# Cross attention of a six-layer decoder: scores as three products of split queries and keys, turned groups in a new order with a wait of their own

### Which function is being tuned?

```python
def _L0_xattn_ref(hidden_states, cond, ...):
    ...
    qx = _fp8_linear_pertensor(ln_out, wqx, wqx_scale, qx_in_scale).reshape(b, s, g, hpg, d)
    qx = _ln(qx, qxln_w, qxln_b)
    kvx = jnp.einsum('bsi,oi->bso', cond, w_kv_x)
    kx, vx = jnp.split(kvx, 2, axis=-1)
    kx = _ln(kx.reshape(b, sc, g, d), kxln_w, kxln_b)
    vx = vx.reshape(b, sc, g, d)
    xout = _gqa(qx, kx, vx).reshape(b, s, nh * d)       # softmax(q k / sqrt(d)) v, float32
    cat = jnp.concatenate([core, xout], axis=-1)
    catq = _div_clamp_fp8(cat, proj_smooth)
    return jnp.einsum('bsi,oi->bso', catq, wproj) * (proj_in_scale * proj_w_scale)
```

### What was edited?

In the cross part alone, the turned queries and keys are split in a high and a low part of the type float32r. ScalarE writes the turned group in float32 (`raw`), waits for that write, and copies it to the high part; VectorE subtracts the high part from `raw` in the place of `raw`. The score of a head becomes three products (high by high, low by high, high by low), 376 columns wide (one column of zeros is added), where it was one float32 matmul of 375 columns. The six groups are turned in another order and into other banks: queries 0, keys 0, keys 1, queries 1, keys 2, keys 3. ScalarE takes the first three ahead of exponentials 0 and 1, as before, and the other three behind them; VectorE makes the first three low parts ahead of the first maximum and the others behind the probabilities of head 1. Scores of head t wait for the groups that they need (`TURNED_FOR`), and the first turning of probabilities waits for all six, as its bank held keys 3. The self part keeps its order, its banks and its float32 scores.

```diff
--- before.py
+++ after.py
@@ -568,14 +568,17 @@
 
     NEXT_AT = {t: t - 1 for t in range(1, 1 + LU)}
 
-    KG = [[0, 1, 2, 3]] if own else [[0], [1], [2], [3]]
-    TG = 2 + len(KG)
-    TBANK = [2, 3, 4] if own else [6, 7, 5, 3, 2, 4]
+    TURNS = [("q", 0), ("q", 1), ("k", 0)] if own else [("q", 0), ("k", 0), ("k", 1), ("q", 1), ("k", 2), ("k", 3)]
+    TG = len(TURNS)
+    KH = GR if own else 1
+    TBANK = [2, 3, 4] if own else [6, 2, 3, 7, 4, 5]
+    SOON = TG if own else 3
+    TURNED_FOR = [TG] * NS if own else [2, 3, 5, 5, 6, 6, 6, 6]
     Y_BANK = 5 if own else 6
     NV = len(kinds)
     NQ = min(NV, 2)
     names = ("xq_landed", "xq_ready", "xv_landed", "xv_ready", "ctx_landed", "ctx_high", "ctx_low", "unit_in_psum", "stat", "centre", "vareps",
-             "rooted", "normed", "v_ready", "turned_in_psum", "turned_ready", "scores_in_psum", "minus_max", "exp_done",
+             "rooted", "normed", "v_ready", "turned_in_psum", "turned_raw", "turned_high", "padded", "turned_ready", "scores_in_psum", "minus_max", "exp_done",
              "inverse", "probs_ready", "probsT_in_psum", "probsT_ready", "cat_in_psum", "cat_scaled", "cat_clipped",
              "cat_exponent", "cat_magic", "cat_shifted", "cat_rounded", "y_in_psum", "x_done", "x_landed",
              "piece_scaled", "piece_high", "piece_low_dve", "piece_low_pool")
@@ -595,8 +598,14 @@
         qn = sb("qn", [S, H, P])
         kn = sb("kn", [KN, KT, GR, P])
         v = sb("v", [KN, KT, GR * P])
-        qT = sb("qT", [P, H, S])
-        kT = sb("kT", [P, GR, NK])
+        if own:
+            qT = [sb("qT", [P, H, S])]
+            kT = [sb("kT", [P, GR, NK])]
+        else:
+            qT_raw, qT_low = raw_and_low(k, ctx, "cross_qT", [P, H, S])
+            kT_raw, kT_low = raw_and_low(k, ctx, "cross_kT", [P, GR, NK + 1])
+            qT = [sb("qT", [P, H, S], F32R), qT_low]
+            kT = [sb("kT", [P, GR, NK + 1], F32R), kT_low]
         carry = sb("carry", [1, 1])
         neg_max = sb("neg_max", [S, H])
         total = sb("total", [S, H])
@@ -828,19 +837,23 @@
 
             def turn(b):
 
-                for g in range(2):
-                    pe.wait_ge(s["normed"], LU * b + g + 1)
-                    if not own:
-                        wait(pe, s["cat_scaled"], 2 * b)
-                    for h in range(4):
-                        mm = pe.transpose(ps[TBANK[g]][:, h * S:(h + 1) * S], qn[:, 4 * g + h, :], k.ident[0:S, 0:S])
-                    mm.then_inc(s["turned_in_psum"], 1)
-                pe.wait_ge(s["normed"], LU * b + LU)
-                for n, groups in enumerate(KG):
-                    for i, g in enumerate(groups):
-                        for j in range(KT):
-                            at = (i * KT + j) * KN
-                            mm = pe.transpose(ps[TBANK[2 + n]][:, at:at + KN], kn[:, j, g, :], k.ident[0:KN, 0:KN])
+                if own:
+                    pe.wait_ge(s["normed"], LU * b + 1)
+                else:
+                    pe.wait_ge(s["normed"], LU * b + LU)
+                    wait(pe, s["cat_scaled"], 2 * b)
+                for n, (kind, g) in enumerate(TURNS):
+                    if own and n:
+                        pe.wait_ge(s["normed"], LU * b + n + 1)
+                    if kind == "q":
+                        for h in range(4):
+                            mm = pe.transpose(ps[TBANK[n]][:, h * S:(h + 1) * S], qn[:, 4 * g + h, :], k.ident[0:S, 0:S])
+                    else:
+                        for i in range(KH):
+                            for j in range(KT):
+                                at = (i * KT + j) * KN
+                                mm = pe.transpose(ps[TBANK[n]][:, at:at + KN], kn[:, j, KH * g + i, :],
+                                                  k.ident[0:KN, 0:KN])
                     mm.then_inc(s["turned_in_psum"], 1)
 
             def project_out(b):
@@ -853,14 +866,17 @@
                 mm.then_inc(s["y_in_psum"], 1)
 
             def scores(b, t):
-                if t == 0:
-                    pe.wait_ge(s["turned_ready"], TG * b + TG)
+                if t == 0 and not own:
+                    pe.wait_ge(s["padded"], 2)
+                if t == 0 or TURNED_FOR[t] > TURNED_FOR[t - 1]:
+                    pe.wait_ge(s["turned_ready"], TG * b + TURNED_FOR[t])
                 if t >= 3:
                     pe.wait_ge(s["exp_done"], NS * b + t - 2)
                 for i in range(HS):
                     h = HS * t + i
-                    mm = pe.matmul(score_bank(t)[0:S, i * NK:(i + 1) * NK], qT[:, h, :], kT[:, h // 2, :],
-                                   start=True, stop=True)
+                    wide = kT[0].shape[2]
+                    mm = product(pe, score_bank(t)[0:S, i * wide:(i + 1) * wide], [part[:, h, :] for part in qT],
+                                 [part[:, h // 2, :] for part in kT], True, True)
                 mm.then_inc(s["scores_in_psum"], 1)
 
             def turn_probs(b, t):
@@ -869,6 +885,8 @@
                     if t == 0:
                         wait(pe, s["x_done"], b - 1)
                 else:
+                    if t == 0:
+                        pe.wait_ge(s["turned_ready"], TG * b + TG)
                     wait(pe, s["probsT_ready"], NS * b + min(t, NS - 2))
                 for i in range(HS):
                     for j in range(KT):
@@ -964,17 +982,23 @@
                     wait(act, s["cat_in_psum"], 2 * b)
                 act.activation(v[:, j, :], unit_bank(LU + j)[0:KN, :], ACT.Copy).then_inc(s["v_ready"], 1)
 
-            def take_turned(b):
-                for n in range(TG):
+            def take_turned(b, which):
+                for n in which:
                     act.wait_ge(s["turned_in_psum"], TG * b + n + 1)
-                    if n < 2:
-                        out = qT[:, 4 * n:4 * n + 4, :].rearrange("p h t -> p (h t)")
-                        at = ln_q
+                    kind, g = TURNS[n]
+                    if kind == "q":
+                        at, rows = ln_q, slice(4 * g, 4 * g + 4)
+                        raw, high = (qT[0], None) if own else (qT_raw, qT[0])
                     else:
-                        out = kT[:, KG[n - 2][0]:KG[n - 2][-1] + 1, :].rearrange("p g t -> p (g t)")
-                        at = ln_k
+                        at, rows = ln_k, slice(KH * g, KH * g + KH)
+                        raw, high = (kT[0], None) if own else (kT_raw, kT[0])
+                    each = S if kind == "q" else NK
+                    out = raw[:, rows, 0:each].rearrange("p h t -> p (h t)")
                     act.activation(out, ps[TBANK[n]][:, 0:out.shape[1]], ACT.Identity, scale=head_ln[:, at:at + 1],
-                                   bias=head_ln[:, at + 1:at + 2]).then_inc(s["turned_ready"], 1)
+                                   bias=head_ln[:, at + 1:at + 2]).then_inc(s["turned_ready" if own else "turned_raw"], 1)
+                    if not own:
+                        act.wait_ge(s["turned_raw"], TG * b + n + 1)
+                        act.activation(high[:, rows, 0:each], raw[:, rows, 0:each], ACT.Copy).then_inc(s["turned_high"], 1)
 
             def exponential(b, t):
                 act.wait_ge(s["minus_max"], NS * b + t + 1)
@@ -1007,10 +1031,11 @@
                 if not own:
                     take_values(b, 0)
                     take_values(b, 1)
-                take_turned(b)
+                take_turned(b, range(SOON))
                 take_values(b, KT - 1)
                 exponential(b, 0)
                 exponential(b, 1)
+                take_turned(b, range(SOON, TG))
                 if one_more:
                     if own:
                         cast_for_values(b + 1, base)
@@ -1032,6 +1057,9 @@
                     high_pieces(act, 1, QS)
                     high_pieces(act, 1, KS)
             act.preload_act_table(ACT.Exp)
+            if not own:
+                for part in kT:
+                    act.activation(part[:, :, NK], k.eps[:, 0:GR], ACT.Copy, scale=0.0).then_inc(s["padded"], 1)
             cast(0)
             high_pieces(act, 0, QS)
             if not own:
@@ -1079,6 +1107,16 @@
                                   score_bank(t)[0:S, 0:HS * NK].rearrange("p (h n) -> p h n", h=HS), AX.X, ALU.max,
                                   negate=True).then_inc(s["minus_max"], 1)
 
+            def turned_low(b, which):
+                for n in which:
+                    kind, g = TURNS[n]
+                    rows = slice(4 * g, 4 * g + 4) if kind == "q" else slice(KH * g, KH * g + KH)
+                    raw, high, low = (qT_raw, qT[0], qT_low) if kind == "q" else (kT_raw, kT[0], kT_low)
+                    dve.wait_ge(s["turned_high"], TG * b + n + 1)
+                    each = S if kind == "q" else NK
+                    dve.tensor_tensor(low[:, rows, 0:each], raw[:, rows, 0:each], high[:, rows, 0:each].bitcast(F32), ALU.subtract)\
+                        .then_inc(s["turned_ready"], 1)
+
```

(3 more changed lines are left out.)

### What did one profiled run look like?

The page is one execution under the profiler, slowest core; times in us unless marked ns, Lnnn a source line. Parts: engine busy times, 40 slices in busy tenths (PEclk is TensorE's granted clock), DMA queues, the critical chain, the costliest instruction groups (busy, mean ns, idle before and its releaser), DMA issues. The chain is left out here.

```text
span 3963.8 us, 54607 instructions
## 1 busy us (share of the span) xinstructions
PE 3510.5 (89%) x18156; PEld 2776.5 (70%) x18156; DVE 2440.0 (62%) x6456; ACT 1662.1 (42%) x3718; POOL 981.5 (25%) x1013
## 2 busy tenths in 40 slices
PE   6883997997899999999999969999499979997999
PEld 4552786786677777777777747888377756665887
DVE  4885886786566666666666666997555542226433
ACT  4553545444334343443434334886233433332222
POOL 2563544543322222332222212001321200000000
PEclk9886998998899999999999979999789989998999
DMA  5003001002000000110000027998500023333000
GB/s 184 14 14 104 0 0 43 22 0 82 18 19 26 19 26 19 61 47 19 26 19 26 9 91 269 404 401 311 177 1 1 1 70 111 103 109 103 18 9 19
DMA packets 98430, 296.86 MB, mean 75 GB/s; under 512 B 25616, under 2 KB 25616, under 8 KB 93024
## 3 DMA queue, kind: packets, MB, share of 16 engines
q1 hardware_dynamic: 91872, 276.46, 19.8%
q0 software_dynamic: 6400, 18.36, 1.5%
HBM read 252.57 MB, written 42.21 MB: 74 GB/s over the span
## 5 line engine op out<-in xcount | busy, mean ns | idle before, releaser
L40 PE MATMUL bank<-cross_w,cross_ctx_part 128*125 128x512 f32 x1536 | 520.6, 420 | 31.8 <-DVE cross_qn L1072 21.9
L40 PEld LDWEIGHTS bank<-cross_w,cross_ctx_part 128*125 128x125 f32 x1536 | 284.2, 188 | 124.5 <-DVE cross_qn L1072 29.1
L40 PE MATMUL bank<-w_low,cross_ctx_part 128*125 128x512 f32 x768 | 304.8, 397 | 0.0
L985 ACT ACTIVATE cross_prob<-bank,cross_neg_max 112x375 f32<-112x375 f32 x256 | 147.5, 576 | 307.0 <-DVE cross_neg_max L1078 307.0
L40 PE MATMUL bank<-moe_wt,moe_zT 128*128 128x448 f32 x1176 | 267.6, 377 | 2.1 <-DVE moe_zT L1624 1.5
L40 PE MATMUL bank<-self_w,self_xq 128*112 128x512 f32 x512 | 216.1, 422 | 52.8 <-DVE w_low L675 30.8
L1078 DVE TENSOR_REDUCE cross_neg_max<-bank 112x1 f32<-112x375 f32 x256 | 132.9, 529 | 206.0 <-PE bank L862 203.3
L1619 DVE TENSOR_TENSOR moe_wt<-moe_raw,moe_wt 128x1792 fp32r<-128x1792 f32 (+1 forms) x111 | 233.0, 2108 | 20.4 <-ACT moe_wt L1526 19.4
L40 PEld LDWEIGHTS bank<-moe_wt,moe_zT 128*128 128x128 f32 x1176 | 217.6, 192 | 18.5 <-issue 1.7
L40 PE MATMUL bank<-mlp_zT,mlp_signs 128*128 128x448 f32 x1024 | 220.9, 368 | 4.7 <-DVE mlp_zT L2233 4.7
L1526 ACT ACTIVATE moe_wt<-moe_raw 128x1792 fp32r<-128x1792 f32 (+1 forms) x111 | 196.9, 1776 | 46.3 <-DMA moe_raw<-in_moe_w 37.9
(11 more groups left out here) (402 smaller groups left out, 8429.1 us busy)
## 6 DMA issues: line engine op xcount, KB each, us to landing
moe_raw<-in_moe_w SPq DMA_DIRECT2D x74, 896.0 KB, 8.2
moe_raw<-in_moe_w SPq DMA_DIRECT2D x37, 1024.0 KB, 8.6
stream<-in_L1f SPq DMA_DIRECT2D x32, 768.0 KB, 4.3
cross_ctx_raw<-in_ctxT SPq DMA_DIRECT2D x32, 750.0 KB, 4.1
wide_ctxT<-in_ctxT SPq DMA_DIRECT2D x16, 750.0 KB, 12.6
wide_ctx_rows<-in_ctx SPq DMA_DIRECT2D x16, 750.0 KB
expert_rows<-a_zeros SPq DMA_DIRECT2D x1, 8960.0 KB, 26.8
moe_zrow<-expert_rows SPq DMA_DIRECT2D x35, 256.0 KB, 8.3
```

The lines of the kernel that those rows point to most:

```text
L40: mm = pe.matmul(out, a, b, start=first and n == 0, stop=last and n == len(pairs) - 1)
L985: op = act.activation(prob[:, t % SLOTS, i, :], score_bank(t)[0:S, i * NK:(i + 1) * NK], ACT.Exp, bias=neg_max[:, h:h + 1], accum_out=tota ...
```

### How long did it take before?

| | before |
|---|---|
| time, median of 3 | 3959.64 us (3954.25 to 3960.07) |
| the profiled execution, its own time | 3965.55 us |
| its span | 3963.8 us |
| TensorE matmul busy (PE) | 3510.5 us, 89% |
| TensorE weight load busy (PEld) | 2776.5 us, 70% |
| VectorE busy (DVE) | 2440.0 us, 62% |
| ScalarE busy (ACT) | 1662.1 us, 42% |
| GpSimd busy (POOL) | 981.5 us, 25% |
| score matmuls of the cross part | from 1024.7 to 2298.5 us of the span |

### Faster or slower?

Run time went up by 2.4%.

| | before | after |
|---|---|---|
| time, median | 3959.86 us (3954.25 to 3968.2, 4 runs) | 4058.22 us (4051.24 to 4059.81, 4 runs) |
| ratio, 95% interval | | 1.0242 (1.0227 to 1.0258) |
| span of the profiled execution | 3963.8 us | 4056.7 us |
| an ordinary cross step (start to start of the low part of the next context) | 39.87 us | 42.58 us |

The kernel became 98 us slower by the medians. The two profiled spans lie 92.9 us apart, and 90.3 us of it between the first and the last split of a context (1028.8 to 2249.4 us before, 1026.4 to 2337.4 us after). In an ordinary step 2.71 us were added.

The account below looks back on a forecast made before the run. The prediction took TensorE, busy for 292.84 of 300 us, to bound the cross part. A 3.3 us stop less about 0.2 us was summed to +3.2 us per step, times 32 about +102 us: 4060 us, range 4005 to 4105.

Parts of the forecast that it names:

- the place counts, and not the average load: Cross part: ScalarE and VectorE have idle time on average, but not between exponential 1 and the next context's split.
- The cost of a late group: ScalarE, between exponential 1 and the context's split: turning, added copy and write wait make some 1.25 us, three about 3.8 us.
- The slack of 0.5 us: Chain from the context's split to the copy of probabilities 0, needed by the turning: only about 0.5 us to spare.
- The net sum: Cross part: added stop less the gain of shorter scores gives +3.2 us per step, times 32 about +102 us.
- a stop of TensorE of 3.3 us a step: Cross step: with one projection of 1.9 us to put between, TensorE stops for about 3.3 us.
- 0.2 us given back by shorter scores: Cross step: of the shorter scores only those behind TensorE's stop still help, about 0.2 us.
- the waits of score 2 and of the first turning for their late groups: TensorE in a cross step: these waits fall inside its stop of about 3.3 us.
- 32 steps of the same size: Cross part: TensorE's time per step counts 32 times over, so +3.2 us per step makes about +102 us.
- What the shorter scores are worth: Cross scores on TensorE: 0.11 us less each, 0.9 us per step, 28 us in all; 3932 us if projections hid the groups.

### Why the prediction came out as it did

Forecast were 4060 us, in a range of 4005 to 4105 us; measured were 4058.2 us.

**The main cause.** The change is slower by 98 us, because an ordinary step of the cross part grew by 2.71 us, and there are 32 steps. Three of the six turned groups moved on ScalarE from ahead of the exponential of head 0 to a place between the exponential of head 1 and the split of the next context (ScalarE's copy of its high part), and each got a second instruction; they hold ScalarE there for 3.45 us. Behind that copy stand the low part of the context on VectorE, an addition, the maximum and the exponential of head 2 and the copy of the first turned probabilities, which TensorE needs before it can go on. With those three groups left out of all steps but the first, the kernel took 3951.9 us instead of 4058.2 us, and a step 39.37 us instead of 42.58 us. With the same instructions put ahead of the exponential of head 0 it took 4001.2 us.

**That the place counts, and not the average load: held.** ScalarE is 42 to 43% busy over the span before and after. The chain has to be read in the step's own order. The new order alone, with float32 scores as before, already cost 36 us (3995.9 us against 3959.7 us).

**The cost of a late group: somewhat too high.** The prediction put 1.25 us on a group, 3.8 us on three. Measured were 3.45 us: the two instructions of queries 1 (the second group of queries) start 1.24 us ahead of the next group's, those of the two key groups 1.11 and 1.10 us ahead of what follows.

**The slack of 0.5 us: held.** It is read from the second of two rows of before:

```profile
1435.59 0.39 PE L40 MATMUL bank<-cross_wo_low,cross_catq 128*112 128x512 f32 x1
...
1438.32 0.44 ACT L996 ACTIVATE cross_probT<-bank 125x336 f32<-125x336 f32 x1
```

The copy of the first turned probabilities ends at 1438.76, 0.48 us ahead of the turning that needs it (1439.24). With the order alone the split came 1.70 us later against the first score, and the step grew by 1.24 us: 0.46 us were absorbed. With the change it came 3.25 us later, and 0.54 us were absorbed.

**The net sum: too high, by the price of the groups.** Forecast were a stop of TensorE of 3.3 us a step (3.8 less 0.5) and 0.2 us given back by shorter scores. That makes 3.1 us and 99 us in 32 steps; the prediction wrote 3.2 us and 102 us. The step grew by 2.71 us: the groups take 3.45 us, 0.54 us are absorbed, and 0.20 us come back because the split can start that much earlier (with the late groups left out it stands 2.41 us behind the first score, and 2.61 us before). So the size of what the shorter scores give back held, but its place did not. The prediction gave it to the scores behind the stop alone; as these times read, it comes from the first two scores, ahead of it. Behind the stop two kernels with the split equally late, one with three products and one with a float32 matmul, differ by only 0.08 us a step (41.03 and 41.11 us).

That the waits of score 2 and of the first turning for their late groups fall inside the time of the whole stop, and aren't paid on top of it, was said rightly. The three new waits in a step are 0.60 us (score 2 waits for the low part of keys 2), 0.33 us (the first turning waits for keys 3) and 1.77 us (the second turning waits for the copied probabilities). Their sum, 2.70 us, is not the whole stop: from the last product of the output projection to the second turning TensorE took 3.65 us before (from 1435.59, the first row above, to 1439.24) and 6.79 us after (1416.25 to 1423.04), 3.14 us more, though two shorter scores lie in it.

**32 steps of the same size: not quite, and luck made up for the error.** Between the first and the last split lie 30 steps. The 26 ordinary ones grew by 2.71 us each, 70 us. In nine of them the clock fell for a spell, and they took 43.2 us, 6 us more in all. The first step and the three around the change of weights (where the second half of the heads begins) grew by 14 us (47.3 to 50.7 us, and 136.7 to 147.2 us together), 3 us more than four ordinary ones. These are 90.3 of the 92.9 us by which the two profiled spans differ; the medians lie 98 us apart, as the profiled execution of before took 3965.6 us, above its median. The forecast came as near as 2 us partly by luck: a step that was put too high and the spells and steps that were left out weigh against each other, and the times of the kernel before alone range over 14 us.

**What the shorter scores are worth: too high where nothing else waits.** The prediction took TensorE as the bound, and so gave 28 us to the shorter scores if the groups were hidden, for a time of 3932 us. A score did fall from 0.64 to 0.52 us, slightly more than forecast, but with the late groups taken away the gain was 0.50 us a step and the time 3951.9 us. In that kernel the three steps around the change of weights also took 3.4 us more than before; why stays open. Between the split and the last normalised keys VectorE and GpSimd set the pace for most of the way: this stretch shrank by 0.32 us, though the scores in it are 0.7 us shorter. TensorE busy for 293 of 300 us was no proof that each of its microseconds counts; before the change it waits 0.5 us a step for normalised queries and 0.5 us for probabilities, and with the late groups left out, when it has less to do, both waits are longer (up to 0.9 and 0.7 us).

### What carries over to other kernels?

An engine that is idle more than half of the time can still set the end, if what is added to it stands between two links of the chain: before moving work on such an engine, write down what stands behind the new place in its program order, and what that releases. When several engines are within some tenths of a microsecond of each other in a step, shortening the one that looks busiest can move the wait to the next one, and only part of the gain is kept (0.50 of 1.0 us a step here). Turning one instruction into two dependent ones costs nearly the sum of their lengths: the second starts only when the first has ended (1.1 to 1.2 us a group here, against 0.6 us for one in a row of its kind).

### What did the hardware show that was not expected?

**TensorE's clock fell in some of the steps that have the new stops.** Two equal stretches of the kernel after, one step long each (length, busy us and instructions by engine, granted clock as a share of full speed, DMA share, GB/s), and 3.3 us of the first:

```profile
1398.56:1441.16 42.60, 39.83 (x196) 33.14 (x196) 29.94 (x100) 18.54 (x40) 9.58 (x11) 0.96 0.07 21
1441.16:1483.76 42.60, 38.73 (x198) 31.97 (x196) 30.25 (x104) 18.99 (x41) 9.86 (x12) 1.00 0.06 21
```

```profile
1423.90:1427.20 3.30, 3.30 (x10) 2.40 (x9) 2.70 (x13) 0.84 (x3) 1.22 (x2) 0.53 0.12 49
```

About 1 us behind the end of the stop of 1.77 us (at 1423.04) the granted clock is 0.53, close to 1.2 GHz, and products of 512 columns follow each other after 0.43 instead of 0.23 us. The second stretch has the same three stops (0.60, 0.33 and 1.77 us) and stays at 2.4 GHz. A step with such a spell took 43.2 us against 42.58 us: of the 1.5 us that 3.3 us at 0.53 would take from TensorE alone (an estimate, 3.3 us times 0.47), about 0.6 us arrive in the step. In the three experiments the granted clock of 1300 to 1600 us was 1.00, also in the kernel with all six groups ahead, where TensorE's longest wait in a step is 1.7 us. Why the clock falls in one step and not in the next stays open. The Trainium skill ("TensorE: Matmul & The Clock Gate", section "HAM oscillation — how this bites in real kernels") tells of a kernel whose waits between bursts of matmuls made the next burst start at the lower clock. The trace agrees for nine of 26 ordinary steps, with a longest wait of 1.77 us; in the other 17 the same stops left the clock alone.

**A subtraction on VectorE took three times as long while GpSimd ran.** In the timeline after:

```profile
1406.56 1.89 POOL L773 TENSOR_TENSOR cross_scaled<-cross_clipped,cross_magic 128x896 f32<-128x896 bf16 x1 [7.12 <-DVE cross_magic L1150]
...
1408.53 1.91 POOL L775 TENSOR_TENSOR cross_catq<-cross_scaled,cross_magic 128x896 fp32r<-128x896 f32 x1
...
1408.97 1.95 DVE L1117 TENSOR_TENSOR cross_qT_low<-cross_qT_raw,cross_qT 128x448 fp32r<-128x448 f32 x1 [2.49 <-ACT cross_qT L1001]
...
1415.53 0.63 DVE L1117 TENSOR_TENSOR cross_qT_low<-cross_qT_raw,cross_qT 128x448 fp32r<-128x448 f32 x1 [0.61 <-ACT cross_qT L1001]
```

The same instruction took 1.95 us where it overlapped GpSimd's rounding of the last outputs, and 0.63 us where GpSimd was idle. It did not set the end here: score 0 followed the last values' unit without a wait. The Trainium skill ("GPSIMD Engine Reference", section "8. Key points") says that GpSimd shares its SBUF interfaces with VectorE and that they contend when a VectorE instruction has two inputs in SBUF, as this subtraction has. The trace agrees (1.95 against 0.63 us); no run here took GpSimd's work away to show it alone.
